# Down product of a mixture of experts with the activations as stationary operand

## What was changed

The down product has the activations `h` as the stationary operand, a batch entry of 128 tokens at a time, and the 256 output features of the weights as the moving one. The sums stand token by feature, in the layout of `res`. The copies by ScalarE, the transposes by TensorE, the buffer `ysb` and two semaphores are gone. VectorE adds the sums to `res` two slots earlier than before (slot 5 of the next block, not 7), straight after the last down product, with the scale that the copies applied.

```diff
@@ ScalarE, moe
-                n = slot // SLOTS - 1
-                if 0 <= n < BLOCKS and slot % SLOTS == 3 * LAG - 1:
-                    act.wait_ge(y_done, TILES * (n + 1))
-                    if n >= 1:
-                        act.wait_ge(y_turned, n)
-                    for c in range(HALF):
-                        tok = SIZES[n] * POS
-                        nc.scalar.activation(ysb[:, c, 0:tok], y_ps[c][:, 0:tok], ACT.Copy,
-                                             scale=1.0 / (H_SCALE * W_SCALE)).then_inc(y_copied, 1)
@@ VectorE, moe
-                if 0 <= n < BLOCKS and slot % SLOTS == 3 * LAG + 1:
-                    dve.wait_ge(y_turned, n + 1)
+                if 0 <= n < BLOCKS and slot % SLOTS == 3 * LAG - 1:
+                    dve.wait_ge(y_done, TILES * (n + 1))
                     for c in range(SIZES[n] // 2):
                         part = res[n][:, 2 * c:2 * c + 2, :]
-                        ins = nc.vector.tensor_tensor(part, part, y_ps[c][:, :].rearrange("p (b f) -> p b f", b=2), ALU.add)
+                        ins = nc.vector.scalar_tensor_tensor(part, y_ps[c][:, :].rearrange("p (b f) -> p b f", b=2),
+                                                             1.0 / (H_SCALE * W_SCALE), part, ALU.mult, ALU.add)
@@ TensorE, down
-                for c in range(HALF):
-                    cols = slice(c * P, (c + 1) * P)
-                    nc.tensor.matmul(y_ps[c][:, 0:tok], w_hi[:, 2, j, cols], h_hi[t % (LAG + 1)][:, 0:tok], start=(j == 0), stop=False)
-                    nc.tensor.matmul(y_ps[c][:, 0:tok], w_lo[:, 2, j, cols], h_hi[t % (LAG + 1)][:, 0:tok], start=False, stop=False)
-                    ins = nc.tensor.matmul(y_ps[c][:, 0:tok], w_hi[:, 2, j, cols], h_lo[t % (LAG + 1)][:, 0:tok], start=False,
-                                           stop=(j == TILES - 1))
+                for b in range(SIZES[n]):
+                    rows_hi = h_hi[t % (LAG + 1)][:, b * P:(b + 1) * P]
+                    rows_lo = h_lo[t % (LAG + 1)][:, b * P:(b + 1) * P]
+                    dst = y_ps[b // 2][:, (b % 2) * FEAT:(b % 2 + 1) * FEAT]
+                    nc.tensor.matmul(dst, rows_hi, w_hi[:, 2, j, :], start=(j == 0 and b % 2 == 0), stop=False, skip_group_check=True)
+                    nc.tensor.matmul(dst, rows_hi, w_lo[:, 2, j, :], start=False, stop=False, skip_group_check=True)
+                    ins = nc.tensor.matmul(dst, rows_lo, w_hi[:, 2, j, :], start=False, stop=(j == TILES - 1), skip_group_check=True)
                 ins.then_inc(y_done, 1)
@@ TensorE, moe
-                b = slot // SLOTS - 1
-                if 0 <= b < BLOCKS and slot % SLOTS == 3 * LAG + 1:
-                    pe.wait_ge(y_copied, 2 * (b + 1))
-                    for bb in range(SIZES[b]):
-                        for c in range(HALF):
-                            col = (bb % 2) * FEAT + c * P
-                            ins = nc.tensor.transpose(y_ps[bb // 2][:, col:col + P], ysb[:, c, bb * P:(bb + 1) * P], eye_sb[:, :])
-                    ins.then_inc(y_turned, 1)
```

More of the change, by code:

```diff
@@ L243, in build @@
         arena = sb("arena", [P, 10 * FEAT])
-        ysb = arena[:, 0:HALF * TOK].rearrange("p (h t) -> p h t", h=HALF)
         kn = [arena[:, (4 + i) * FEAT:(5 + i) * FEAT] for i in range(2)]
@@ L403, in build @@
         y_done = sem("y_done")
-        y_copied = sem("y_copied")
-        y_turned = sem("y_turned")
         y_added = sem("y_added")
```

## The program it belongs to

```python
x = x + wkv(layernorm(x), ctx)                  # a scan over positions
x = x + moe(layernorm(x))                       # below
x = x + attention(layernorm(x), ctx, ctx)       # 8 heads
x = x + ball_ffn(layernorm(x))                  # 256x256 product and norms

def moe(x):                                     # x: 2048 tokens by 256
    scores = softmax(x @ gate_w.T)              # 16 experts, top 6 kept, renormalised to combine
    for e in range(16):                         # inner width 176
        g, u = split(x @ w13[e].T)
        out += combine[:, e:e+1] * ((silu(g) * u) @ w2[e].T)   # the down product
    return out + swiglu(x, sw13, sw2)           # shared expert, inner width 352
```

## The kernel as it stood

| | before |
|---|---|
| time, median of 3 runs | 744.18 us (742.48 to 746.13) |
| the profiled execution, its own time | 741.49 us |
| its span | 739.7 us |
| granted TensorE clock, mean | 0.934 |
| PE busy / DVE busy / ACT busy / POOL busy | 588.2 / 576.5 / 402.0 / 447.3 us |
| PE busy from 330 to 450 us, at clock 1.00 | 110.40 of 120 us |
| DVE busy from 330 to 450 us | 98.10 of 120 us |
| down products with 512 columns / 256 columns, a weight load each | 450 / 300 |
| transposes of the sums on PE | 32 |
| copies of the sums on ACT | 10, median 0.569 us |
| adds of the sums on DVE | 8, median 0.686 us |

### One profiled run, no edit

The page is one execution under the profiler, slowest core; times in us unless marked ns, Lnnn a source line. Parts: engine busy times, 40 slices in busy tenths (PEclk is TensorE's granted clock), DMA queues, the critical chain, the costliest instruction groups (busy, mean ns, idle before and its releaser), DMA issues.

```text
span 739.7 us, 13684 instructions
## 1 busy us (share of the span) xinstructions
PE 588.2 (80%) x4570; PEld 340.7 (46%) x4570; DVE 576.5 (78%) x1196; ACT 402.0 (54%) x804; POOL 447.3 (60%) x457
## 2 busy tenths in 40 slices
PE   0256668999889999888998999999987878785664
PEld 0144346544344544434554544444556756653342
DVE  7666998779997687999968678898786768665654
ACT  4467456353645634455566474555665555666382
POOL 3477778446874634769556467585664656766351
PEclk9999789999999999999999999999999999986555
DMA  6454313131313123231221232313202222212000
GB/s 203 134 152 121 119 31 107 57 96 52 93 43 100 38 63 100 79 87 54 84 78 46 54 108 60 91 55 90 69 26 63 78 79 74 62 47 58 26 10 14
DMA packets 61430, 55.51 MB, mean 75 GB/s; under 512 B 8544, under 2 KB 49536, under 8 KB 61360
## 3 DMA queue, kind: packets, MB, share of 16 engines
q1 hardware_dynamic: 61360, 54.64, 25.2%
HBM read 48.12 MB, written 6.49 MB: 74 GB/s over the span
## 4 chain that ended last, share of the span: by engine, by line
PE 35%; DVE 31%; issue 13%; ACT 9%; POOL 8%; DMA 2%; SPq 1%; ACTq 0%; POOLq 0%; DVEq 0%
PE gate_ps L1123 8%; PE up_ps L1123 7%; DVE th L866 3%; DVE th L873 3%; DVE mx L911 3%; PE y_ps L1135 3%; DVE hb L885 3%; POOL pr_lo L633 3%; PE y_ps L1136 3%; PE y_ps L1137 3%; PE av_ps L1220 3%; DVE now L1033 2%; ACT pr L753 2%; PE score_ps L1184 2%; PE score_ps L1199 2%
## 5 line engine op out<-in xcount | busy, mean ns | idle before, releaser
L633 POOL TENSOR_TENSOR pr_lo<-pr,pr_hi 128x512 f16<-128x512 f32 x120 | 144.4, 1206 | 57.4 <-ACT pr_hi L758 55.4
L698 ACT ACTIVATE th<-gate_ps 128x512 f32<-128x512 f32 (+1 forms) x125 | 63.4, 507 | 170.8 <-PE gate_ps L1123 112.3
L598 POOL TENSOR_TENSOR h_lo<-hb,h_hi 128x512 f16<-128x512 f32 (+1 forms) x125 | 131.1, 1050 | 33.2 <-ACT h_hi L706 32.9
L873 DVE TENSOR_TENSOR th<-th,cb 128x512 f32<-128x512 f32 (+1 forms) x110 | 95.6, 869 | 13.0 <-DMA cb<-c_scratch 9.3
L866 DVE SCALAR_TENSOR_TENSOR th<-th,gate_ps 128x512 f32<-128x512 f32 (+1 forms) x125 | 71.0, 568 | 40.9 <-ACT th L698 40.5
L1123 PE MATMUL up_ps<-xT_hi,w_hi 128*128 128x512 f16 (+1 forms) x250 | 86.2, 345 | 20.6 <-DVE hb L885 20.4
L911 DVE TENSOR_REDUCE mx<-score_ps 128x2 f32<-128x512 f32 x112 | 76.7, 684 | 29.8 <-PE score_ps L1184 29.1
L1135 PE MATMUL y_ps<-h_hi,w_hi 128*128 128x512 f16 (+1 forms) x250 | 86.5, 346 | 12.5 <-POOL h_lo L598 7.7
L1123 PE MATMUL gate_ps<-xT_hi,w_hi 128*128 128x512 f16 (+1 forms) x250 | 86.8, 347 | 8.3 <-DVE th L866 8.1
L753 ACT ACTIVATE pr<-score_ps 128x512 f32<-128x512 f32 x128 | 75.2, 588 | 30.3 <-PE score_ps L1199 22.9
L1123 PE MATMUL gate_ps<-xT_hi,w_lo 128*128 128x512 f16 (+1 forms) x250 | 86.5, 346 | 0.0
(11 more groups left out here) (154 smaller groups left out, 1289.4 us busy)
## 6 DMA issues: line engine op xcount, KB each, us to landing
cb<-c_scratch SPq DMA_DIRECT2D x24, 256.0 KB, 3.3
qz<-experts SPq DMA_DIRECT2D x13, 384.0 KB, 3.4
arena<-experts SPq DMA_DIRECT2D x12, 384.0 KB, 3.2
cb<-c_scratch SPq DMA_DIRECT2D x28, 128.0 KB, 3.0
ks<-k_scratch SPq DMA_DIRECT2D x96, 32.0 KB, 1.8
qz<-q_scratch SPq DMA_DIRECT2D x96, 32.0 KB, 1.8
cb<-c_scratch SPq DMA_DIRECT2D x12, 224.0 KB, 3.0
cb<-c_scratch SPq DMA_DIRECT2D x12, 192.0 KB, 2.8
```

Source lines behind the costliest of these rows:

```text
L598: nc.gpsimd.tensor_tensor(h_lo[t % (LAG + 1)][:, 0:tok], hb[t % 2][:, 0:tok], h_hi[t % (LAG + 1)][:, 0:tok], ALU.subtract).then_inc(h_lo_r ...
L633: nc.gpsimd.tensor_tensor(pr_lo[(8 * m + e) % 3][:, :], pr[e % 2][:, :], pr_hi[e % 4][:, :], ALU.subtract).then_inc(pr_lo_ready, 1)
L873: nc.vector.tensor_tensor(th[:, 0:tok], th[:, 0:tok], cb[c % 3][:, 0:tok], ALU.mult).then_inc(route_used, 1)
```

## On the chip

Run time went down by 1.1%.

| | before | after |
|---|---|---|
| time, median of 4 runs each | 743.33 us (741.33 to 746.13) | 735.40 us (733.26 to 736.36) |
| ratio after to before | | 0.9887 (95% interval 0.9846 to 0.9927) |
| the profiled execution, its own time | 741.49 us | 735.79 us |
| its span | 739.7 us | 733.9 us |
| PE / DVE / ACT / POOL busy | 588.2 / 576.5 / 402.0 / 447.3 us | 588.4 / 573.6 / 398.1 / 446.3 us |

The kernel became faster by 1.1%, about 8 us.

The account below looks back on a forecast made before the run. TensorE and VectorE were taken to alternate in setting the pace in blocks 1 to 3. Savings of 4.8, 3.6 and about 1 us (at most some 9), less about 3.5 and some absorption, left about 4 net: 740.2 us, range 735 to 745.

Parts of the forecast that it names:

- The product costs the same: Down product in blocks of four entries: twelve products of 256 columns cost as much as six of 512, weight loads hidden.
- The wait for the adds goes: At block ends, TensorE's idle wait for VectorE's two adds before the next down product disappears: 4.8 us in all.
- The transposes are worth 3.6 us: At block ends, removing TensorE's 32 transposes of about 0.11 us each saves 3.6 us, more where the clock is low.
- 3.5 us given back by VectorE, and more absorbed behind it: VectorE's direct wait for the last down product costs 0.5 to 1 us at five boundaries; other waits absorb part of the rest.
- The last block's end: Copies, transposes and add stand in series ahead of the last attention; about 1 us of that should go.

## Afterwards

### Why the gain came, and was twice the forecast

**The main cause.** The changed kernel took 735.40 us against 743.33 us. At the end of each block of tokens TensorE stopped and waited for VectorE to take the sums out of the two PSUM banks, because VectorE could only do so after copies on ScalarE and transposes on TensorE. With the new layout VectorE adds straight from the banks two slots earlier, and the adds end 1.0 to 2.4 us before TensorE needs the banks. TensorE's wait of 4.8 us in four places is gone. With only the adds moved back by two slots, 4.6 us of that wait returned, and the time rose from 735.40 to 739.51 us, half of the gain.

The traces say how the gain is made up. All kernels share the tanh that ScalarE computes once for each tile of the mixture. Read there, in stretches in which the clock did not fall, the changed kernel gained 8.0 us on the kernel before at the first four block ends. With the adds moved back it gained 2.8 us, with the transposes put back alone 5.4 us. So the earlier adds are worth 5.2 us and the transposes 2.6 us. These two make 7.8 of the 8.0 us.

**The product costs the same: right.** It was forecast that twelve products of 256 columns cost as much as six of 512. They start 0.109 us and 0.216 us apart. The kernel before with its products so cut took 742.0 us, a ratio of 0.9989 (0.9966 to 1.0013). For an isolated matmul at full clock the Trainium skill, "TensorE: Matmul & The Clock Gate", section "Back-to-back issue gap", has N / 2.4 + 2.5 ns, an estimate of 216 and 109 ns here. For a stream of weight loads and matmuls the same section of the Trainium skill has about 131 ns with 512 columns. In this case's trace every product loads its own weights, and the distances are 216 and 109 ns: they agree with the first figure and not with the second, and the measurement decides. The Trainium skill, "Perfetto Trace Analysis", section "Matmuls" under "Optimizing Tensor Performance", says that larger matmuls are more efficient where possible; between these two sizes the trace shows no such gain, 0.216 us against twice 0.109 us.

**The wait for the adds goes: right.** It was put at 4.8 us from the rows. Undoing it cost 5.2 us at the four block ends. What makes the 0.6 us beyond the 4.6 us of the wait itself was not isolated.

**The transposes are worth 3.6 us: a little too large.** Of the 32, 28 stand at the first four block ends, or 3.1 us. Put back alone, where nothing waits for them, they cost 0.44, 0.87, 0.87 and 0.42 us there. They cost their full length at three ends and half of it at the fourth. The times do not show it: that kernel took 733.09 us, no more than the changed one, with a higher granted clock (0.928 to 0.937 in its four executions, 0.919 to 0.933 in those of the changed kernel). Together the two terms were forecast at 7.9 us for the four ends and came to 7.8; one was too small and the other too large by about as much, so the closeness of the sum is in part luck.

**The step that failed: 3.5 us given back by VectorE, and more absorbed behind it.** The forecast had VectorE held by 0.5 to 1 us at each block end in its new direct wait for the last down product. It counted that as lost one for one, since VectorE is nearly as full as TensorE, and cut the rest again because VectorE might absorb it, down to 4 us net. The hold was 1.9 us in four places, the longest 0.6 us. Its predecessor, the wait for the transposes at the same place, had been 1.8 us, so almost nothing was new. Nor is time on VectorE there lost one for one. One more VectorE instruction of 0.68 us at each block end, 2.7 us at the first four, took 0.4 us of the 8.0 us gained, and the time was 735.77 us against 735.40. At the end of block 1 the adds ended 1.0 us before TensorE needed them, or 0.4 us with the extra instruction. A share of busy time, 98 of 120 us for VectorE over a long stretch, said nothing about the few microseconds at a block end. In the kernel before, the chain of waits from 262 to 280 us runs through TensorE, with the adds as its only VectorE piece.

**ScalarE's copies as such: no effect.** The ten copies put back on ScalarE alone, with nothing waiting for them, left 734.47 us and the same gain at each block end to 0.01 us. They mattered only as the first link of the chain that ended in the adds.

**The last block's end.** About 1 us was forecast to go there. The adds of the last block start at 657.57 us in place of 665.66, so 8.1 us earlier. At the eleventh attention, some 40 us ahead of them, the changed kernel had been 7.8 us earlier. In both kernels the clock was at its lower level for part of the way between the two, so what this end itself brought is not shown. The profiled execution of the changed kernel then lost 2 us, with the clock at 0.50 over 22 us in which the kernel before had 0.66. So its span is only 5.8 us shorter, where the medians of the times differ by 7.9 us.

### What to carry to other kernels

When a buffer is handed from one engine to another through a chain of copy, transpose and add, ask of each link whether its engine sets the pace there, and price the chain by how long the engine that needs the buffer back stands still. Here some 4.5 us of copies on ScalarE cost nothing when put back without the dependence. The transposes on TensorE, which sets the pace at the block ends, cost 2.6 of 3.1 us. The late adds cost 5.2 us. Before subtracting a new wait on a second engine, look at whether that engine waited at the same place before, and how long before the need its result is ready.

Compare traces at instructions that both kernels share, close before and close behind the place that changed, and look up the granted clock in between. Read at one late instruction, the reciprocal of the ninth attention, about 1 us came from the clock and not from the step under test: there the transposes seemed to cost 1.5 us and the extra VectorE instruction nothing. Read across each block end, the traces of the changed kernel with and without the copies agree to 0.01 us, where the timed runs spread over 3 us.

### What was not expected of the hardware

The same work can be followed by a fall of the granted clock in one execution and not in another. From 386.0 to 390.0 us of the changed kernel's profiled execution TensorE was busy for 2.19 us, and from 390.1 to 393.5 us the clock was at its lower level. At the same work the kernel before (389.6 to 393.6 us) and the changed kernel with the transposes put back (387.4 to 391.4 us) were busy for 2.19 us too, and their clock stayed at 1.00. That one fall cost 1.0 us.

The granted clock of the last, attention-only stretch differs between executions of nearly the same work as well. One profiled execution had 0.50 over the 22 us in which two others had 0.66 and 0.67, and that moved the end by about 2 us, as much as a fourth of the change's effect. And the kernel with 32 useless transposes took 733.09 us (732.11 to 735.94), no more than the one without them, 735.40 us (733.26 to 736.36), although it had gained 2.6 us less at the block ends.
